# The first index tile in two halves, the last products by token tile, and many calls in another order

### What does this kernel compute?

```python
x = x + RGLRU(LN(x))       # gates by 16 blocks of 16x16, then h = a*h + b*x over the sequence
x = x + LUT_FFN(LN(x))     # 688 inner features; each weight is lut[index], 16 entries
x = x + ATTENTION(LN(x))   # scores between features, 256 x 256 per sequence
x = x + TERNARY_FFN(LN(x)) # weights quantised to -s, 0, s per group of 64; inner RMS norm

def lut_linear(x, idx, lut):
    return jnp.einsum('bsh,oh->bso', x, lut[idx])

def ternary_ffn(x):
    gate, up = jnp.split(x @ ternary_quant(w_gate_up).T, 2, axis=-1)
    return rms_norm(silu(gate) * up) @ ternary_quant(w_proj).T
```

### Which lines change?

The first index tile is given as an input of its own, in two halves of 256 columns, and loaded by two transfers. Its powers, its masks and its lookups are made by halves, and two of the three parts of the table are spread after the first half's masks. The zeros are a tile of 128 columns, read four times over in a broadcast, and there are 15 products of zeros where there were 17. At the end the last two blocks of inner features are finished for token tile 2 and then for token tile 3, whose sum now lies in a bank of its own, so that `result(2)` waits for tile 2 alone. Many calls of ScalarE, VectorE and GpSimd stand in another order; of TensorE's only the first and the last change. The kernel's outputs are the same.

```diff
+FIRST = LC // 2
-        blank = sb("blank", [P, LC], BF16)
+        blank = sb("blank", [P, P], BF16)
+        LAST_BANK = 0
...
-            load_idx(0)
+            load_first(0)
+            load_first(1)
             load_x(0)
...
# GpSimd
+            spread_rows()
             first_step()
-            spread_rows()
...
# VectorE
+            def first_powers(a, h):
+                if h == 0:
+                    dve.wait_ge(idx_in[0] if a else idx_a, 16)
+                src = idx[0][:, a * LC:(a + 1) * LC].rearrange("p (j w) -> p j w", w=FIRST)
+                v.tensor_scalar(i16(power[0][:, 2 * h:2 * h + 2, a * FIRST:(a + 1) * FIRST]), src, IDX_BIT - 8 * h, IDX_LOW,
+                                ALU.logical_shift_left, ALU.bitwise_or).then_inc(pw_ok if a else pw_a, 1)
+
+            def first_masks(a):
+                if a == 0:
+                    dve.wait_ge(step_in, 1)
+                col = slice(a * FIRST, (a + 1) * FIRST)
+                v.tensor_scalar(mask[0][:, :, col], power[0][:, :, col], step[:], BYTE_ZEROS, ALU.mult,
+                                ALU.add)._wait_ge(pw_ok if a else pw_a, 2).then_inc(mk_ok if a else mk_a, 1)
...
+                z = bank[LAST_BANK][:, 0:D] if t == TT - 1 else halves(bank[DOWN_BANK[b]])[:, t % ST, :]
+                v.scalar_tensor_tensor(xr[:, t, :], z, t_ri[:, t:t + 1], xr[:, t, :], ALU.mult,
+                                       ALU.add)._wait_ge(t_y[b], t % ST + 1 if b else 1).then_inc(y_ok[b], 1)
...
+            byte_steps()
             clear_blank()
-            byte_steps()
             groups()
             table_parts()
             gate_bias()
             table_spread(0)
+            first_powers(0, 0)
+            first_powers(0, 1)
+            first_masks(0)
+            softplus(0)
+            first_powers(1, 0)
+            softplus(1)
+            first_powers(1, 1)
             table_spread(1)
+            softplus(2)
             table_spread(2)
-            softplus(0)
-            powers(0, 0)
-            softplus(1)
-            powers(0, 1)
-            softplus(2)
-            masks(0)
+            softplus(3)
             ln_stats(1, 0)
             ln_stats(1, 1)
+            softplus(4)
             ln_mean(1, 0)
-            softplus(3)
             ln_mean(1, 1)
-            softplus(4)
+            first_masks(1)
             ln_var(1, 0)
             powers(1, 0)
             powers(1, 1)
...
# TensorE
-                    mm(bank[TERN_BANK][:], blank[:, 0:P], blank[:], start=True, stop=True)
+                    mm(bank[TERN_BANK][:].rearrange("p (j c) -> p j c", c=P), blank[:], blank[:, None, :].to_broadcast([P, LC // P, P]), start=True, stop=True)
+
+            def first_lookup(a, e):
+                if a + e == 0:
+                    pe.wait_ge(tab, 4 + PARTS)
+                hit = mask[0][:].bitcast(FP8).rearrange("p j (w e) -> p j w e", e=GROUPS)
+                col = slice(a * FIRST, (a + 1) * FIRST)
+                for k in range(PARTS):
+                    for j in range(4):
+                        last = mm(lookup_bank(0)[j * QUAD:(j + 1) * QUAD, col], table[:, e, k, :], hit[:, j, col, e],
+                                  start=(e, k) == (0, 0), stop=(e, k) == (GROUPS - 1, PARTS - 1))
+                        if e + k + j == 0:
+                            last._wait_ge(mk_ok if a else mk_a, 1)
+                if a:
+                    last.then_inc(mk_used, 1)
...
+            def down_place(t):
+                return bank[LAST_BANK][:, 0:D] if t == TT - 1 else halves(bank[DOWN_BANK[t // ST]])[:, t % ST, :]
+
...
+            def t_finish(t):
+                for m in (NT - 2, NT - 1):
+                    last = products([(down_place(t), [(h[:, m, t * P:(t + 1) * P], td[:, m, :]) for h in (th_hi, th_lo)])], False, m == NT - 1, t_lo[1], m + 1)
+                last.then_inc(t_y[1], 1)
...
-            warm_up(17)
-            lookup(0, 0)
...
+            warm_up(15)
+            first_lookup(0, 0)
...
             t_down(5, 1)
-            t_down(6, 1)
-            t_down(7, 1)
+            t_finish(2)
+            t_finish(3)
```

More of the change, by code:

```diff
@@ L59, with build @@
 assert 0 < REST <= HALF and GROUP == HALF
-def build(nc, x, gate_small, gu_idx, gr_idx, dn_idx, wq, wk, wv, wo, w_gu, w_pr, out):
+def build(nc, x, gate_small, first_idx, gu_idx, gr_idx, dn_idx, wq, wk, wv, wo, w_gu, w_pr, out):
     x_tok = x.rearrange("b l d -> (b l) d").rearrange("(t p) d -> p t d", p=P)
@@ L225, in build @@
         x_ok = [None] + [sem(f"x_ok{k}") for k in range(1, 4)]
+        pw_a, mk_a, idx_a = sems("pw_a mk_a idx_a")
         pw_ok, mk_ok, mk_used, lk_hi, lk_out = sems("pw_ok mk_ok mk_used lk_hi lk_out")
@@ L278, in load_x, with load_first @@
                 sy.dma_start(xr[:, tiles(b), :], x_tok[:, tiles(b), :]).then_inc(x_in[b], 16)
+            def load_first(a):
+                sy.dma_start(idx[0][:, a * LC:(a + 1) * LC], first_idx[a]).then_inc(idx_in[0] if a else idx_a, 16)
             def load_idx(l):
@@ L283, in load_idx @@
                     sy.wait_ge(pw_ok, 2 * (l - IR + 1))
-                src = dn_idx[c] if kind == "D" else gu_idx[l] if c < GCH else gr_idx[f]
+                src = dn_idx[c] if kind == "D" else gu_idx[l - 1] if c < GCH else gr_idx[f]
                 sy.dma_start(idx[l % IR][:, 0:2 * lookup_width(l)], src).then_inc(idx_in[l], 16)
@@ L393, in _ @@
             gate_blocks()
+            load_ternary(0)
+            ln_pow(1, 1)
             load_ternary(1)
-            ln_pow(1, 1)
-            load_ternary(0)
             ln_pow(2, 0)
@@ L539, in _ @@
             decay_square(1, 0)
+            decay(0, 0)
             gate_tanh(0, 1, 0)
-            decay(0, 0)
             ln_norm_odd(1, 1)
@@ L552, in _ @@
             lookup_high(4)
+            gate_tanh(1, 0, 1)
             ternary_abs(1)
-            gate_tanh(1, 0, 1)
             decay_square(0, 1)
@@ L557, in _ @@
             lookup_high(5)
-            decay(0, 1)
             ln_copy(2, 0)
@@ L562, in _ @@
             ternary_mean(0, 1)
+            decay(0, 1)
             decay(1, 1)
@@ L570, in _ @@
             f_high(0, 0)
+            f_high(1, 0)
             ternary_mean(1, 0)
             f_silu(2, 0)
-            f_high(1, 0)
             f_high(2, 0)
@@ L584, in _ @@
             f_high(0, 1)
-            ternary_out(0)
             f_silu(1, 1)
             ternary_mean(1, 1)
+            f_high(1, 1)
             f_silu(2, 1)
+            f_high(2, 1)
             ln_norm_odd(3, 0)
-            f_high(1, 1)
+            ternary_abs(2)
             f_silu(3, 1)
-            f_high(2, 1)
-            ternary_abs(2)
             ln_copy(3, 0)
@@ L597, in _ @@
             ternary_mean(2, 0)
+            ternary_out(0)
             f_high(4, 1)
@@ L616, in _ @@
             ternary_mean(4, 0)
+            v_copy(1)
             ln_norm_odd(4, 0)
-            v_copy(1)
             ternary_out(3)
@@ L639, in _ @@
             t_silu(4, 0)
+            t_high(3, 0)
             t_square(3, 0)
-            t_high(3, 0)
             t_silu(5, 0)
@@ L645, in _ @@
             ln_norm_odd(4, 1)
+            t_square(4, 0)
             t_silu(6, 0)
-            t_square(4, 0)
             ln_copy(4, 1)
             t_square(5, 0)
+            t_high(6, 0)
             t_square(6, 0)
-            t_high(6, 0)
             t_silu(7, 0)
@@ L654, in _ @@
             t_square(7, 0)
+            t_silu(1, 1)
             t_high(0, 1)
-            t_silu(1, 1)
             t_square(0, 1)
-            t_high(1, 1)
             ternary_out(5)
             t_silu(2, 1)
+            t_high(1, 1)
             t_square(1, 1)
             t_silu(3, 1)
+            t_square(2, 1)
             t_high(2, 1)
-            t_square(2, 1)
+            t_high(3, 1)
             t_silu(4, 1)
-            t_high(3, 1)
-            t_high(7, 0)
             t_square(3, 1)
             t_silu(5, 1)
+            t_high(7, 0)
+            t_high(4, 1)
             t_square(4, 1)
-            t_high(4, 1)
-            t_high(5, 1)
             t_square(5, 1)
             t_silu(6, 1)
+            t_square(6, 1)
             t_silu(7, 1)
-            t_square(6, 1)
+            t_high(5, 1)
             t_high(6, 1)
+            t_square(7, 1)
             t_high(7, 1)
-            t_square(7, 1)
         @block.vector
@@ L794, in powers @@
                 ins.then_inc(pw_ok, 1)
+            def first_powers(a, h):
[10 more added lines that the diff above has]
+                                ALU.add)._wait_ge(pw_ok if a else pw_a, 2).then_inc(mk_ok if a else mk_a, 1)
             def masks(l):
                 w = lookup_width(l)
-                if l == 0:
-                    dve.wait_ge(step_in, 1)
                 if l >= MR:
@@ L902, in result @@
                     dve.wait_ge(t_rin, b + 1)
-                v.scalar_tensor_tensor(xr[:, t, :], halves(bank[DOWN_BANK[b]])[:, t % ST, :], t_ri[:, t:t + 1],
```

(123 more changed lines are left out.)

### Where does the old version spend its time?

How to read it: one execution, slowest core, us unless ns; L and a number is a source line. 1 busy time by engine, 2 the same in 40 slices (tenths; PEclk the granted TensorE clock), 3 DMA queues, 4 the chain that set the end, 5 groups by cost and what they waited for, 6 DMA issues and landing times.

```text
span 123.6 us, 2752 instructions; the slowest of 8 cores (122.8 to 123.6 us)
## 1 busy us (share of the span) xinstructions
PE 116.0 (94%) x1009; PEld 86.3 (70%) x1009; DVE 100.0 (81%) x254; ACT 81.8 (66%) x165; POOL 27.3 (22%) x55
## 2 busy tenths in 40 slices
PE   3999998999999999999999998999789999999990
PEld 1334543554576579999984886756589999999980
DVE  3799979998499768799888997299689997885942
ACT  4103699969799546627495669732999979597800
POOL 6509700002000002001201004002200365335720
PEclk9999999999999999999999999999999999999999
DMA  0894496860000000000700502500070000000022
GB/s 19 176 298 156 66 177 115 243 176 0 8 0 0 5 0 0 0 5 0 82 6 0 90 0 20 68 0 0 0 85 0 5 0 0 0 3 5 0 85 85
DMA packets 5293, 6.11 MB, mean 49 GB/s; under 512 B 544, under 2 KB 3872, under 8 KB 5280
## 3 DMA queue, kind: packets, MB, share of 16 engines
q1 hardware_dynamic: 3648, 4.36, 12.5%
q0 software_dynamic: 1632, 1.57, 10.1%
HBM read 6.98 MB, written 0.52 MB: 61 GB/s over the span
## 4 chain that ended last, share of the span: by engine, by line
PE 79%; DVE 8%; ACT 4%; DMA 4%; issue 2%; DVEq 0%; POOLq 0%
PE bank L1162 49%; PE bank L1199 18%; PE bank L1188 5%; DMA q_b<-w_gu 4%; PE bank L1179 3%; PE bank L1252 2%; PE bank L1321 2%; DVE n_lo L783 1%; ACT fw_hi L446 1%; ACT q_a L481 1%; PE bank L1218 1%; ACT g_ta L451 1%; DVE f_sh L834 1%; DVE xr L754 1%; DVE q_a L863 1%
## 5 line engine op out<-in xcount | busy, mean ns | idle before, releaser
L1199 PE MATMUL bank<-mask,table 128*32 128x512 fp8e4 (+1 forms) x432 | 25.3, 377 | 0.0
L1199 PEld LDWEIGHTS bank<-mask,table 128*32 128x32 bf16 x432 | 10.9, 94 | 11.8 <-issue 2.1
L1162 PE MATMUL bank<-n_hi,tw 128*128 128x256 f32 x64 | 16.5, 294 | 1.2 <-DVE n_lo L783 1.2
L378 POOL TENSOR_TENSOR ln_rs<-ln_ve,minus_half 128x2 f32<-128x2 f32 x8 | 6.1, 765 | 48.0 <-DVE ln_ve L769 47.8
L1162 PE MATMUL bank<-n_lo,tw 128*128 128x256 f32 x64 | 15.8, 282 | 0.0
L1162 PEld LDWEIGHTS bank<-n_hi,tw 128*128 128x128 f32 x64 | 12.2, 190 | 2.0 <-DVE n_lo L783 1.8
L1162 PE MATMUL bank<-n_hi,fw_hi 128*128 128x256 f32 x44 | 13.3, 302 | 0.0
L383 POOL TENSOR_TENSOR t_acc<-t_acc,t_sq 128x256 f32<-128x256 f32 x12 | 9.6, 800 | 15.3 <-ACT t_sq L526 14.6
L1162 PE MATMUL bank<-n_hi,fw_lo 128*128 128x256 f32 x44 | 12.4, 282 | 0.0
L1162 PE MATMUL bank<-n_lo,fw_hi 128*128 128x256 f32 x44 | 12.4, 282 | 0.0
L1162 PEld LDWEIGHTS bank<-n_lo,tw 128*128 128x128 f32 x64 | 12.2, 191 | 0.1
(11 more groups left out here) (136 smaller groups left out, 300.4 us busy)
## 6 DMA issues: line engine op xcount, KB each, us to landing
idx<-gu_idx SPq DMA_DIRECT2D x4, 256.0 KB, 6.2
q_b<-w_gu POOLq DMA_DIRECT2D x4, 256.0 KB, 4.5
idx<-dn_idx SPq DMA_DIRECT2D x3, 256.0 KB, 4.1
xr<-L_attn_x SPq DMA_DIRECT2D x2, 256.0 KB, 6.1
q_b<-w_pr POOLq DMA_DIRECT2D x2, 256.0 KB, 4.7
out<-xr SPq DMA_DIRECT2D x4, 128.0 KB, 1.7
idx<-gr_idx SPq DMA_DIRECT2D x2, 192.0 KB, 3.4
qkw<-L_attn_Wq SPq DMA_DIRECT2D x1, 256.0 KB, 3.9
```

Source lines behind the costliest of these rows:

```text
L378: g.tensor_tensor(rs[k][:, tiles(b)], ve[k][:, tiles(b)], minus_half[:], ALU.pow)._wait_ge(ln_ve[k], b + 1).then_inc(ln_rs[k], 1)
L1162: ins = mm(place, l, r, start=first and begins, stop=last and i == len(terms) - 1, skip_group_check=True)
L1199: last = mm(lookup_bank(l)[j * QUAD:(j + 1) * QUAD, :], table[:, e, k, :], hit[:, j, 0:w, e], start=(e, k) == (0, 0), stop=(e, k) == (GROU ...
```

### How fast was the old version?

| | |
|---|---|
| median of the timed runs | 125.51 us |
| the profiled execution | 125.47 us |
| its span on the slowest core (all cores 122.8 to 123.6) | 123.6 us |
| PE busy | 116.0 us, 94% |
| DVE busy | 100.0 us, 81% |
| ACT busy | 81.8 us, 66% |
| POOL busy | 27.3 us, 22% |
| idle time of PE that ended on another engine, all of it | 4.3 us in 5 waits |
| share of PE in the chain that ended last | 79% |

### What did the forecast say?

TensorE was taken to bound the kernel, working almost without a break from 8.44 to near 120.5 us. The sum 125.51 - 0.40 (end) - 0.1 (start) = 125.0 was rounded up to 125.1 us for new small stalls, range 124.4 to 125.8 us.

### Faster or slower?

The edit saved 0.72% of the run time.

The kernel takes 124.58 us, the median of 8 runs (124.33 to 125.21), beside 125.56 us for the kernel before on the same chip. The ratio is 0.9928, with a 95% interval of 0.9911 to 0.9945: 0.90 us less (0.69 to 1.12). Disturbed runs, six in all and each of 128.7 us or more, stand outside every ratio, mean and median but the 125.56 us just given, which counts the one of them at 139.51 us.

The account below looks back on a forecast made before the run.

Parts of the forecast that it names:

- The last products by token tile take 0.40 us off: At the kernel's end: tile 2's result runs under tile 3's products, one result and store follow the last product; 0.40 us less.
- The other reorderings give nothing: Between start and end: the remaining changes of order were given no gain, with 0.3 us of spread either way.
- The start gives about 0.1 us, by an earlier mask of the second index tile: At the start: second tile's mask, done at 11.03 us, moves between 0.5 us earlier and 0.2 us later; about 0.1 us gained.
- The first lookup begins some 0.4 us earlier: At the start: TensorE's first lookup could begin some 0.4 us before 8.44 us, as two fewer products of zeros also allow.
- VectorE gets about 0.73 us more to do before the second mask: At the start, before the second tile's mask: two more table spreads, 0.53 us, and about 0.2 us for split operations.
- the earlier landing: At the start: the first half of the first index tile was estimated to land 0.6 to 1.1 us earlier.
- The waits behind n_lo (1.2 us) and xn (0.6 us) stay: Between start and end: TensorE's 1.2 us stall behind n_lo stays; of the 0.6 us behind xn little goes.

### Why was the prediction right in direction and short in size?

The forecast was 125.1 us, faster, in a range of 124.4 to 125.8 us. The time was 124.58 us, inside the range and 0.5 us below the forecast; faster had been given a chance of 0.62. The main cause of the gain is the end of the kernel: finishing the last two blocks for token tile 2 and then for tile 3, alone, took the kernel from 125.74 us to 125.25 us (ratio 0.996), and with one exchange in ScalarE's order to 125.06 us (0.9949). The whole change reached 0.9928, and 0.9934 when it was run again. The new start gives the rest, 0.15 to 0.2 us, and not where the forecast looked for it.

- *The last products by token tile take 0.40 us off.* Right, by mechanism and size. With VectorE's result for tile 2 computed under the four products of tile 3, the results end 0.80 us after the start of the last product, where they ended 1.20 us after it, on every core. The RMS factor is there 0.12 us before VectorE begins (119.35 and 119.47 us). The cores' mean span fell by 0.45 us with this part alone.
- *The other reorderings give nothing.* This is the step that failed, by one call. The sums of squares on TensorE wait for ScalarE's square of the last block, and ScalarE made the rounded copy of that block first, which nobody needed so soon. The square was done at 117.67 us (117.27 + 0.40); TensorE's next product, due at 117.82 us, started at 117.93 us, and the stretch around the sums took 1.11 us. With the square first it takes 0.94 us. The exchange alone on top of the new last products gave these 0.17 us in the trace and 0.20 us in the cores' mean span. In the profile the wait could be read only from distances between starts, the first of them 0.23 us where it is otherwise 0.12 us; the list of waits, on which the forecast relied, has no line for it. Of the rest of the new order it was right: with the middle in its old order but the start and the end new, the kernel is within 0.1 us of the whole change, and TensorE's sequence from the 25th product after the first tile to the last takes 106.28 us beside 106.30 us.
- *The start gives about 0.1 us, by an earlier mask of the second index tile.* The size is near, the mechanism is not. The mask was to move by between 0.5 us earlier and 0.2 us later. It is done at 11.06 us instead of 10.99 us in the median of eight cores, and with only the start changed at 11.32 us beside 11.12 to 11.33 us for three kernels with the old start: it did not come earlier. In TensorE's 25th product after the first tile 0.07 us are left (13.03 instead of 13.10 us), and the mean span with the start changed alone is lower by 0.04 us, at a ratio of 0.9994 (0.9979 to 1.0009). What the start does give lies outside the spans, of which the forecast did not speak: the time of a run exceeds the span of its slowest core by 1.73 to 1.76 us with the new start and by 1.91 to 1.93 us with the old one, in the mean of every kernel. Why is not shown; with the start changed alone it drowned in the scatter of the slowest core. That the sum of the start came near 0.1 us was luck.
- *The first lookup begins some 0.4 us earlier.* In the median of the six cores that can be counted it begins at 7.57 us instead of 7.86 us. The forecast set this by the indices' landing and by two products of zeros fewer, and left out a third condition: the first lookup waits for all three parts of the table, and two of these now stand behind the first half's masks. On the eight cores the first half's mask is done 1.15 to 1.74 us before the first lookup. On half of them the lookup begins 0.14 to 0.15 us after the last part of the table, which holds it; on the others the zeros last that long.
- *VectorE gets about 0.73 us more to do before the second mask.* Right in size. From its first powers at 5.21 us to the second tile's mask at 11.15 us a core of the changed kernel without any idle VectorE needs 5.94 us; before it was 5.23 us (5.80 to 11.03). These 0.71 us have eaten what the earlier landing brought: with only the start changed the first powers began 0.5 to 0.8 us earlier in the median core than in the three kernels with the old start on that chip (the forecast's estimate was 0.6 to 1.1 us). The halved mask takes 0.75 + 0.72 us where the whole one took 1.29 us. The Trainium skill (VectorE: DVE Perf Modes, section "The TRN2 errata — SBUF-src ops pay a fixed extra latency per instruction") says that such operations pay a fixed extra per instruction, so that many small tiles pay it many times; the trace agrees, with 0.18 us more for two masks than for one.
- *A wait that was not foreseen at the start.* On some cores VectorE stands still before the layer norm's statistics until the tokens land: 0.19 us on the slowest core of the profile after, 0.9 us on that of the whole change run again. The tokens' transfer is issued at 2.42 us instead of 1.97 us, behind the second half of the indices. Cores of the kernel before had this wait as well (1.19 us on one), so its cost to the change is not settled.
- *The waits behind n_lo (1.2 us) and xn (0.6 us) stay.* Right: both are there with the same lengths.

The parts now add up to about what was measured: 0.40 us behind the last product, 0.17 us around the sums, 0.07 us in the first stage and 0.15 to 0.2 us outside the spans are some 0.8 us, beside 0.83 us (0.59 to 1.07) and 0.90 us (0.69 to 1.12) for the whole change. What stays open is what the last of these parts is made of.

### What carries over to other kernels?

When an engine works without a break from its first result to its last, look at what follows its last instruction: split the last accumulation so that each part can be finished, scaled and stored under the next one; here that was worth 0.4 us for a bank and four moved products. On a side engine, run first what the full engine waits for, and look for such places in the distances between its instructions' starts, since the wait of some 0.1 us here stood in no list of waits. An earlier first result is worth little while the second still comes when it came: follow the feeding engine to the second and third piece, count what was moved in front of them, and look at everything that the first consumer waits for. A mask that was done early helped nothing while the table it is multiplied by came 1 us later. Last, compare the time of the run with the spans as well: here 0.15 to 0.2 us of the gain stood in no core's span.

### What was not expected of the hardware?

Cutting a lookup into halves of 256 columns did not slow TensorE's products: on every core 48 of 256 columns took 1.27 to 1.32 us from the first start to the last, where 48 of 512 columns took 2.50 to 2.57 us. The price of the split was VectorE's, and a short wait of TensorE for the second half's mask, 0.29 us of its weight loads on the core shown.

The first loads land at times that differ between cores and runs: VectorE's first work on the first half of the index tile began between 3.88 and 5.22 us on the eight cores of the profile after, and between 3.79 and 5.82 us with the start changed alone. Halving the tile gained less than this scatter.
